# The triangular inverse in two groups of eight tiles, both on GpSimd

### What does this kernel compute?

```python
q = l2norm(heads(silu(t @ Wq))); k = l2norm(heads(silu(t @ Wk)))
v = heads(silu(t @ Wv)); beta = sigmoid(t @ Wb)
def step(S, inp):                       # one chunk of 16 tokens, every batch and head
    kk = einsum('bhid,bhjd->bhij', ki, ki)
    T = eye + where(strict, bi[..., :, None] * kk, 0.0)
    U = solve_triangular(T, bi[..., None] * (vi - ki @ S), lower=True)
    O = qi @ S + where(incl, qi @ ki^T, 0.0) @ U
    S_new = S + ki^T @ U
x = x + (t + O @ Wo)                    # then layer norm, top-2 of 8 experts, residual
```

### What does the change do?

The inverse is made in two groups of eight tiles with six heads per lane (QT = 2, HS = 2, LH = 6), and all eliminations are issued on GpSimd.

- Group 0 (tiles 0 to 7) is loaded behind step 3 and eliminated in GpSimd's program behind its own work of steps 4 to 7: m = 0 to 3, 4 to 7, 8 to 11, 12 to 14. SyncE's queue waits for it behind step 6, stores it, and goes on with step 7.
- Group 1 (tiles 8 to 15) is loaded at the end of the projection stage and eliminated by GpSimd in the first five tiles of the scan, three m per tile, behind `spread` and, in tile 0, behind ten weight DMAs. SyncE's queue waits for it ahead of tile 6 as before; the load of mtc that waits for its store is now that of tile 8.
- VectorE loses all 120 elimination instructions (90 in the projection stage, 30 in the scan); GpSimd gets 60 with twice the elements each.
- The loads and stores of the lanes are two DMAs of 64 partitions per group in place of four of 32.
- The eight memsets of `xh` and `xl` move from GpSimd's end of the scan to the head of the routing stage, and TensorE waits for them (`one_rows`) ahead of its first transposes there.
- GpSimd's program of the projection stage becomes a loop for the steps 0 to 3 and straight code for 4 to 7.

```diff
-QT, HS = 4, 4
-INVERSE = ((0, 0, 3, 5, 7), (7, 9, 11, 13, 15))
+QT, HS = 2, 2
+LP = 128 // HS
+INVERSE = {4: (0, 4), 5: (4, 8), 6: (8, 12), 7: (12, 15)}
...
-        def eliminate(eng, lane_n, lane_m, m, done, first):
+        def eliminate(eng, math, lane_n, lane_m, m, done, first):
...
-            nc.vector.tensor_tensor(
+            math.tensor_tensor(
...
-            nc.vector.tensor_tensor(below, below, pr, ALU.subtract).then_inc(done, 1)
+            math.tensor_tensor(below, below, pr, ALU.subtract).then_inc(done, 1)
...
                 # SyncE, projection stage
-                        if b % 2:
-                            q = b // 2
+                        if b == 3:
                             for j in range(2):
                                 sp.wait_ge(st_n[j], ONE + 16 * (b + 1))
-                            load_lanes(sp, lane_n[q], q, ln_ld[q] if q < QT - 1 else last_ld)
-                            if q:
-                                sp.wait_ge(s_inv, ONE + 2 * (CH - 1) * q)
-                                store_lanes(sp, lane_m[q - 1], q - 1, st_m[q - 1])
+                            load_lanes(sp, lane_n, 0, ln_ld)
+                        if b == 6:
+                            sp.wait_ge(s_inv, ONE + 2 * (CH - 1))
+                            store_lanes(sp, lane_m, 0, st_m)
+                    for j in range(2):
+                        sp.wait_ge(st_n[j], ONE + 16 * B)
+                    load_lanes(sp, last_n, 1, last_ld)
...
                 # GpSimd, projection stage
+                    def inverse(b):
+                        lo, hi = INVERSE[b]
+                        if lo == 0:
+                            pool.wait_ge(pads, ONE + 2 + CH + 1)
+                            pool.wait_ge(ln_ld, ONE + 16 * HS)
+                        for m in range(lo, hi):
+                            eliminate(pool, nc.gpsimd, lane_n, lane_m, m, s_inv, ONE)
...
-                    batch_steps(pool, step)
+                    with pool.Fori(0, B // 4) as r:
+                        step(2 * r, 0, r, 2)
+                        step(2 * r + 1, 1, r, 2)
+                    for b in range(B // 2, B):
+                        step(b, b % 2, b // 2, 2 if b + 2 < B else 1 if b + 1 < B else 0)
+                        inverse(b)
...
                 # SyncE, scan
-                        if c == 4 * (QT - 1):
+                        if c == NT // 2:
                             sp.wait_ge(last_st, 16 * HS)
...
                 # GpSimd, scan: behind spread and expert_in of tile c
+                            pool.wait_ge(last_ld, 16 * HS)
                         elif c % 2 == 1 and c >= 5:
                             expert_in((c - 1) // 2)
+                        for m in range(min(3 * c, CH - 1), min(3 * c + 3, CH - 1)):
+                            eliminate(pool, nc.gpsimd, last_n, last_m, m, last_inv, 0)
...
                 # VectorE, scan
-                    dve.wait_ge(last_ld, 16 * HS)
-                    for m in range(5):
-                        eliminate(dve, last_n, last_m, m, last_inv, 0)
...
-                        for m in range(min(5 + 2 * c, CH - 1), min(7 + 2 * c, CH - 1)):
-                            eliminate(dve, last_n, last_m, m, last_inv, 0)
...
             # GpSimd, routing
+                for u in range(4):
+                    nc.gpsimd.memset(xh[u][HC:HC + 1, :, :], 1.0).then_inc(one_rows, 1)
+                    nc.gpsimd.memset(xl[u][HC:HC + 1, :, :], 0.0).then_inc(one_rows, 1)
+                pool.wait_ge(one_rows, ONE + 8)
...
             # TensorE, routing
+                pe.wait_ge(one_rows, ONE + 8)
```

More of the change, by code:

```diff
@@ L124, in store_lanes @@
             for g in range(HS):
-                eng.dma_start(d_mt[4 * q:4 * q + 4, :, :].rearrange("t (c i) w -> (t c) i w", i=CH)
+                eng.dma_start(d_mt[8 * q:8 * q + 8, :, :].rearrange("t (c i) w -> (t c) i w", i=CH)
                               [:, :, g * LH * CH:(g + 1) * LH * CH],
-                              lanes[32 * g:32 * g + 32, :, :, :].rearrange("p i h j -> p i (h j)")).then_inc(done, 16)
-        def eliminate(eng, lane_n, lane_m, m, done, first):
+                              lanes[LP * g:LP * g + LP, :, :, :].rearrange("p i h j -> p i (h j)")).then_inc(done, 16)
+        def eliminate(eng, math, lane_n, lane_m, m, done, first):
             rows, w = CH - 1 - m, m + 1
@@ L200, in program @@
             ptw = [sbm(f"ptw{u}", [128, 3, 4, 2 * CH]) for u in range(2)]
-            lane_n = [sbm(f"lane_n{q}", [128, CH, LH, CH]) for q in range(QT - 1)] + [last_n]
-            lane_m = [sbm(f"lane_m{q}", [128, CH, LH, CH]) for q in range(QT - 1)] + [last_m]
+            lane_n = sbm("lane_n", [128, CH, LH, CH])
+            lane_m = sbm("lane_m", [128, CH, LH, CH])
             t_ready, t_added, tT_filled, tT_out = sem("t_ready"), sem("t_added"), sem("tT_filled"), sem("tT_out")
@@ L233, in program @@
             s_inv = sem("s_inv")
-            ln_ld = [sem(f"ln_ld{q}") for q in range(QT - 1)]
-            st_m = [sem(f"st_m{q}") for q in range(QT - 1)]
+            ln_ld, st_m = sem("ln_ld"), sem("st_m")
             with nc.Block() as block:
@@ L286, in _ @@
                         sp.wait_ge(st_q[u], ONE + 16 * (B // 2))
-                    for q in range(QT - 1):
-                        sp.wait_ge(st_m[q], ONE + 16 * HS)
-                        sp.wait_ge(st_m[q], ONE + 16)
+                    sp.wait_ge(st_m, ONE + 16 * HS)
                 @block.gpsimd
@@ L517, in step @@
                             sums(b + 1, 1 - u)
-                        inverse(b, 0)
                         dve.wait_ge(bt_done, ONE + b + 1)
                         scores_out(b, 0)
-                        inverse(b, 1)
                         if ahead == 2:
@@ L525, in step @@
                             norm(b + 1, 1 - u)
-                        inverse(b, 2)
                         scores_out(b, 1)
-                        inverse(b, 3)
-                    def inverse(b, place):
-                        q = b // 2 - 1
-                        if q < 0:
-                            return
-                        lo, hi = INVERSE[b % 2][place:place + 2]
-                        if lo == 0 and hi:
-                            dve.wait_ge(pads, ONE + 2 + (CH + 1) * (q + 1))
-                            dve.wait_ge(ln_ld[q], ONE + 16 * HS)
-                        for m in range(lo, hi):
-                            eliminate(dve, lane_n[q], lane_m[q], m, s_inv, ONE + 2 * (CH - 1) * q)
                     tokens(0, 0)
@@ L655, in program @@
         owner = sb("owner", [1, SL], mybir.dt.int32)
-        xh = [sb(f"xh{u}", [HC + 1, 2, TP], f16) for u in range(4)]
-        xl = [sb(f"xl{u}", [HC + 1, 2, TP], f16) for u in range(4)]
         count16 = sb("count16", [128, TP], f16)
@@ L805, in _ @@
                     chain(nc.gpsimd.tensor_tensor(gtl[:, :, :], gts[:, :, :], gth[:, :, :], ALU.subtract))
-                    for u in range(4):
-                        chain(nc.gpsimd.memset(xh[u][HC:HC + 1, :, :], 1.0))
-                        chain(nc.gpsimd.memset(xl[u][HC:HC + 1, :, :], 0.0))
                     chain(nc.gpsimd.memset(ones[:, :], 1.0))
@@ L1170, in program @@
         x16 = [sbr(f"x16{u}", [128, 2 * C], f16) for u in range(4)]
+        xh = [sbr(f"xh{u}", [HC + 1, 2, TP], f16) for u in range(4)]
+        xl = [sbr(f"xl{u}", [HC + 1, 2, TP], f16) for u in range(4)]
         xw = [sbr(f"xw{u}", [128, C]) for u in range(4)]
```

11 lines of the change are left out of this document (6 added, 5 removed).

### What did one profiled run look like?

How to read it: one execution, slowest core, us unless ns; L and a number is a source line. 1 busy time by engine, 2 the same in 40 slices (tenths; PEclk the granted TensorE clock), 3 DMA queues, 4 the chain that set the end, 5 groups by cost and what they waited for, 6 DMA issues and landing times. The chain is left out here.

```text
span 548.4 us, 20441 instructions
## 1 busy us (share of the span) xinstructions
PE 374.8 (68%) x8195; PEld 307.2 (56%) x8195; DVE 335.7 (61%) x753; ACT 195.3 (36%) x436; POOL 192.9 (35%) x302
## 2 busy tenths in 40 slices
PE   0588548664126877699983541289999999999810
PEld 0355335443114766577772431179999999999700
DVE  3647577787743356367776669236666666666517
ACT  3456345333022435377675430132222222222200
POOL 1431111110035122346555320335556656554310
PEclk9979677766556567599997555579999999999975
DMA  5013325225269214567871210111221212231054
GB/s 187 0 47 132 83 75 138 92 86 131 71 148 289 85 47 152 132 219 223 247 209 64 62 60 0 27 46 52 57 55 59 60 58 61 59 57 40 32 196 170
DMA packets 47363, 54.99 MB, mean 100 GB/s; under 512 B 21766, under 2 KB 41766, under 8 KB 47176
## 3 DMA queue, kind: packets, MB, share of 16 engines
q1 hardware_dynamic: 39402, 29.42, 17.8%
q0 software_dynamic: 7616, 23.21, 15.0%
q10 hardware_dynamic: 288, 1.57, 0.7%
HBM read 35.47 MB, written 18.71 MB: 99 GB/s over the span
## 5 line engine op out<-in xcount | busy, mean ns | idle before, releaser
L1439 PE MATMUL ps<-xs,w_up 128*128 128x256 f16 x552 | 78.8, 275 | 0.3 <-issue 0.3
L1555 POOL DMA_INDIRECT d_y<-yo,give x46 | 49.6, 1079 | 66.3 <-DVE yo L1526 59.3
L1542 POOL DMA_INDIRECT row<-d_x,take x46 | 46.1, 1002 | 42.3 <-POOLq L1190 28.5
L1439 PEld LDWEIGHTS ps<-xs,w_up 128*128 x552 | 54.1, 99 | 7.7 <-issue 0.5
L775 POOL TENSOR_SCALAR kx<-kvt,cst 128x192 f32<-128x192 f32 x32 | 29.4, 935 | 69.7 <-PE ps L1074 32.3
L1519 DVE TENSOR_TENSOR hl<-hw,hh 128x512 f16<-128x512 f32 x69 | 49.5, 718 | 2.4
L1483 ACT ACTIVATE xb<-xs 64x256 f16<-64x256 f16 x23 | 9.6, 417 | 114.2 <-DVE xs L1507 114.2
L1526 DVE COPY yo<-ps 128x384 f32<-128x384 f32 x23 | 12.8, 557 | 56.4 <-PE ps L1458 56.4
L1458 PE MATMUL ps<-pjh,hh 128*128 x276 | 45.5, 247 | 0.8 <-DVE hl L1519 0.7
L1458 PE MATMUL ps<-pjh,hl 128*128 x276 | 45.3, 246 | 0.0
L1458 PE MATMUL ps<-pjl,hh 128*128 x276 | 45.3, 246 | 0.0
(11 more groups left out here) (221 smaller groups left out, 933.1 us busy)
## 6 DMA issues: line engine op xcount, KB each, us to landing
pjs<-wproj POOLq DMA_DIRECT2D x8, 576.0 KB, 7.1
d_kv<-kvw SPq DMA_DIRECT2D x8, 384.0 KB, 2.5
d_pt<-ptw SPq DMA_DIRECT2D x16, 192.0 KB, 2.4
kvt<-d_kv SPq DMA_DIRECT2D x16, 192.0 KB, 3.3
pt<-d_pt SPq DMA_DIRECT2D x16, 192.0 KB, 3.1
x_sb<-wfc POOLq DMA_DIRECT2D x8, 384.0 KB, 5.1
fcs<-wfc POOLq DMA_DIRECT2D x8, 384.0 KB, 5.5
d_q<-qw SPq DMA_DIRECT2D x8, 192.0 KB, 2.7
```

What stands on the lines that cost most here:

```text
L1439: last = nc.tensor.matmul(ps[:, NP * u + m // 2, (m % 2) * WIDE:(m % 2 + 1) * WIDE], w[k][:, m * 128:(m + 1) * 128], x, start=(k == 0), st ...
L1542: nc.gpsimd.indirect_dma_start(row[s % RB][:, half, :], None, d_x.rearrange("p t c -> (p t) c"), bass.IndirectOffsetOnAxis(ap=take[:, at:a ...
L1555: nc.gpsimd.indirect_dma_start(d_y, bass.IndirectOffsetOnAxis(ap=give[:, at:at + 1], axis=0), yo[s % YB][:, half, :], None).then_inc(s_ysc ...
```

### What were the times without the change?

| | us |
|---|---|
| median of 3 runs (lowest, highest) | 551.8 (551.0, 553.49) |
| the profiled execution's own time | 550.21 |
| its span, first to last instruction | 548.4 |
| busy in the span: TensorE, VectorE, ScalarE, GpSimd | 374.8, 335.7, 195.3, 192.9 |
| mean granted TensorE clock (1 is 2.4 GHz) | 0.787 |

### What happened to the run time?

The kernel now needs 4.8% less time.

The changed kernel takes 526.0 us, median of 4 runs (522.16 to 527.62), against 551.4 us of the kernel before (551.0 to 553.49): a ratio of 0.952, 95% interval 0.946 to 0.959. It is 25.4 us faster. The forecast was 515 us within 503 to 537, so the direction and the range held and the size was 11 us too good. The profiled run is the fastest of the four, 522.16 us with a span of 520.6; it is 8.9 us above the 513.3 that the sum gave for it.

A forecast was written before the change was run, and what follows sets the result against it. VectorE, its eliminations queued ahead of `scores_out` and `norm`, was taken to bound the projection stage. Gains of 28.9 there and 9.0 in the scan, less 1.0 in routing, took 550.2 to 513.3; median 515 us, range 503 to 537.

The forecast's parts named there:

- GpSimd's price: Eliminations on GpSimd: 2.8 ns per element plus 0.27 us fixed per instruction, 31 us per group.
- the bounds 2.1 and 3.5: GpSimd's ns per element: 2.1 as for contiguous operands, 3.5 with VectorE's 1.66 times surcharge; 25 and 37 us per group.
- the lean case: Rival: eliminations at 2.1 ns per element without contention, 38.3 + 9.8 us gained, 504 us; chance 0.12.
- GpSimd's path in the projection stage: Steps 4 to 7: GpSimd ends at 118.1, later than VectorE's 111.8; scan starts at 127.3, 28.9 us gained.
- squares of batch 5 are done at 77.7 ... Then: elimination of step 4: Projection stage: start of GpSimd's path, from 57.27 plus two steps of 10.28 us, the first elimination following directly.
- The clock rival: Projection stage: TensorE at half clock in the new steps costs up to 12 us, 527 us; chance 0.08.
- so the stall of 7.1 goes: Scan, tile 6: kvt lands at about 217 when TensorE asks for it; no stall ahead of `w_and_u`, 9.0 us gained.
- `spread` behind the eliminations: Scan, tiles 1 to 4: `spread` waits behind GpSimd's eliminations, but the later `kx` stays hidden, costing nothing.
- Routing: Eight memsets now ahead of TensorE's first transposes: 2.5 us at most, partly covered, 1.0 us lost.
- The exclusive port: Rival: VectorE's port-using instructions never overlap GpSimd's, adding 12.6 us to GpSimd's path instead of 4.2, 523 us; chance 0.18.
- GpSimd too slow: Rival: strided operands cost GpSimd far more; 539 us at 4.2 ns, slower kernel from 5.0; chances 0.07 (4 to 5), 0.10 (over).
- the moved work doesn't matter: Rival: something other than the eliminations sets the projection steps, so moving them gains nothing; no chance of its own given.

The follow-up runs named there:

- e11: Changed kernel with the scan's eliminations (group 1) back on VectorE, six heads per lane, the projection stage still on GpSimd: 529.2 us, ratio 0.963.
- e2: Changed kernel with the scan's store of group 1, and SyncE's wait for its eliminations, moved behind the loads of mtc, kvt and qt of tile 6: 516.75 us.
- e3: Changed kernel with the load of group 1's lanes moved from the end of the projection stage into the scan, behind the loads of tile 0: 523.7 us.
- e5: Changed kernel without the 30 eliminations of the scan and SyncE's wait for them, lanes still loaded and stored: 524.4 us, ratio 0.955.
- e4: Changed kernel with TensorE's wait for the eight memsets in the routing stage moved behind its first transposes: 523.6 us, ratio 0.955.
- e6: Changed kernel without group 0's eliminations m = 8 to 14 (steps 6 and 7), SyncE waiting for m = 7 only: 520.1 us, ratio 0.950.

### Why was the prediction right, and where it was off?

**GpSimd's price: right.** 29.8 us for a group against 31, products of 1.12 and subtractions of 1.32 us at 384 elements against "about 1.3", the four portions within 0.5 us each. Its 27.8 us busy less 30 x 0.19 fixed are 22.1 us for 8160 elements, 2.7 ns each, in the middle between the bounds 2.1 and 3.5; the lean case fell with it. The 27.8 hold some contention, which the sum priced apart: with the shortest time of each shape in all profiles a group would take 25.9 us, 2.5 ns per element. The Trainium skill (GPSIMD Engine Reference, section 7) states half as much again for reads with a wide inner step; by that the price was estimated at 3.2 ns and 34 us. These rows show 29% over the 2.1 ns of contiguous operands (18% with the shortest times), in instructions of which one of two operands has the wide step; so the rule holds in direction and not in size here.

**GpSimd's path in the projection stage: the end 3.4 us late, from terms of both signs.** From the first elimination to the last it took 34.65 us (86.05 to 120.7) where the sum had 40.4: the group 1.2 less, and of the 1.0 for tokens and 4.2 for contention only 0.6 appeared outside the group. Against it the start was 8.35 us late, for two reasons. The step that failed is "squares of batch 5 are done at 77.7 ... Then: elimination of step 4": no term stood there for the load of the group, which is issued when `nw` of step 3 has been stored and lands 5.4 us after its issue, and GpSimd waits 5.63 for it. The other 2.7 us are the early steps, forecast at 10.28 each. Lastly the tail, 9.2 in the sum, took 10.0, again from terms of both signs: the store of the group and the load of the last one took 1.28 us each to issue, where the sum had 2.7 and 2.6 of the four DMAs of before; but two of the stores behind that of the group took 1.84 and 1.72 us to issue, 0.3 to 0.5 for those of the two tiles ahead. So 2.7 + 5.6 - 5.75 + 0.8 = 3.4: that the stage came so near its 127.3 is in part luck.

**The clock rival happened in part.** In the earlier trace rows the step without eliminations ran at 1.00. After, of three such steps one ran at 1.00 and two at 0.72 to 0.73, and they took 33.5 us in place of 30.8. The reason given against this rival, that "gaps in the new steps 2 and 3 are those of step 1", held in step 2 only: ahead of the `sums` that end steps 1 to 3 VectorE waited 5.00, 2.82 and 3.33 us for the squares, 2.83 in step 1 of before, and step 2 is the one at full clock. Whether the longer gaps are the cause of the lower clock or come of it, the rows do not tell. Why one step loses the clock and the next does not, and why it is another one in the next run, stays open.

**The scan: the step that failed is "so the stall of 7.1 goes".** The half ahead of it was right, with room: the last elimination came 50.3 us after the start of the scan, forecast 53.7, before 61.2. From there the sum went on with 3.6 us of issue and a landing as before. But the burst of SyncE moved to where five weight DMAs of GpSimd go out, the store is of twice the bytes, and kvt took 9.3 us to land. That is the term mis-sized, about 6.5 us of landing, and with it the clock of the tile. e11 parts it: about 1.2 us for the doubled store, 5.3 for the weights beside it. e2 takes kvt out from behind the store: the scan falls to 136.2, and 135.9 was the forecast. That the two agree so well is in part luck: the tile gained 10.0 there and tiles 0 to 5 gained 1.1, but the start lost 1.8 and the next tile 0.8. The start lost 1.8 us after, too, from the start of the scan to the first `w_state` 11.25 after, 9.46 before: the load of the last group, not waited for, stands ahead of the first loads of the scan. e3 gave these back and lost them one tile later, so the place of this load is not shown to be worth anything. The sum of the scan: 3.3 gained at tile 5 to 6, 0.9 lost at the next, 1.8 lost at the start, 0.9 gained in tiles 0 to 5, 0.2 behind: 1.7.

**`spread` behind the eliminations: right.** It was costed at nothing, and e5 shows nothing.

**Routing: 1.0 us lost was forecast, 0.2 gained measured.** TensorE starts its transposes 1.8 us later, as expected or worse, but the time was taken up: without that start ScalarE waits for a store of `x`, before and in e4.

**The exclusive port: fell as a price on the path.** VectorE's rows in step 5 of the kernel after, in order of time, and a pair alone at the end:

```profile
97.35 1.13 DVE L521 TENSOR_TENSOR nw<-nw,beta 128x192 f32<-128x192 f32 x1
...
101.43 1.24 DVE L502 COPY qn<-qw 128x384 f32<-128x384 f32 x1
...
123.65 0.36 DVE L521 TENSOR_TENSOR nw<-nw,beta 128x192 f32<-128x192 f32 x1
```

VectorE's instructions took up to three and a half times as long beside an elimination (0.36 to 1.13, the copy 0.36 to 1.24). So one sign that the prediction gave for being wrong came: pairs of `nw` stretched to about a GpSimd instruction (1.0 to 1.4 us). GpSimd's own were stretched too, but by less: the product of 378 elements took 1.40 us in step 5 and 1.09 in step 6. Against the shortest time of the same form, VectorE's instructions of steps 4 to 7 took about 9 us longer in all, GpSimd's 30 eliminations 1.9. The Trainium skill (SBUF — State Buffer, Who interferes with whom) states that a VectorE instruction with two SBUF inputs and a GpSimd instruction that reads SBUF block each other; the stretched rows agree, and here VectorE bore most of it. In steps 4 and 5 that was off the path, where VectorE still waited 4.50 and 2.14 us for the squares; at the end it was 1.8 us from the path, as e6 shows. The rival "GpSimd too slow" fell with the price, "the moved work doesn't matter" with the 25 us.

**The median** stood 3.9 us above the profiled run, against 1.6 before, so 2.3 of the 11 us are that the profile fell on the fastest run.

### What carries over to other kernels?

Cost a moved step with its transfers to their landing, not to their issue: ask for each load what waits for it, and for each large store which small load stands behind it in the same queue and what other queue is sending then. When a wait on an engine goes away, the burst that it held back moves too; look where it lands before counting the stall as gone. A large store that nobody needs soon belongs behind the loads that the next tile needs.

### What did the runs show of the hardware?

- Beside each other VectorE paid more than GpSimd: in the projection stage about 9 us over the shortest times of the same instructions, single ones up to three and a half times theirs, against 1.9 us of 27.8 for GpSimd's eliminations.
- GpSimd pays only 12% to 33% more for a broadcast and strided operands at 384 elements (1.12 and 1.32 us in the projection stage, 1.32 and 1.23 in the scan) than for contiguous ones (0.996), where VectorE paid 66% per element.
- A DMA issue behind a store of 768 KB in the same queue took 1.7 to 1.9 us on SyncE in four places, 0.3 to 0.6 in most other places; and a load of 192 KB behind such a store took 9.3 us to land with five weight DMAs beside it and 4.0 us without them (e11), where 4.3 is the median.
